# Indirect DMAs with and without a wait for the group two in front: a vision-transformer block with a graph layer, on one core

**Trace summary.** The page is one execution under the profiler, slowest core; times in us unless marked ns, Lnnn a source line. Parts: engine busy times, 40 slices in busy tenths (PEclk is TensorE's granted clock), DMA queues, the critical chain, the costliest instruction groups (busy, mean ns, idle before and its releaser), DMA issues. The chain is left out here.

```text
span 3885.6 us, 29570 instructions
## 1 busy us (share of the span) xinstructions
PE 2057.3 (53%) x8091; PEld 935.4 (24%) x8091; DVE 2236.5 (58%) x3952; ACT 1170.1 (30%) x1736; POOL 2462.9 (63%) x2477
## 2 busy tenths in 40 slices
PE   0453559988876868686765216866854400000035
PEld 0123444333322323232222102322321200000024
DVE  8889997888567676767667645555421020201346
ACT  0120004554543434343433114544653300000001
POOL 1000006777777777777777777777777777777674
PEclk9976778998888989897988558988977755555567
DMA  4110004544434444443432333333332411111133
GB/s 112 25 27 0 1 11 72 100 79 75 72 65 84 74 77 79 76 79 71 78 71 46 57 44 78 80 76 78 95 101 59 140 29 10 28 10 26 40 109 117
DMA packets 651928, 247.86 MB, mean 64 GB/s; under 512 B 552388, under 2 KB 632692, under 8 KB 649332
## 3 DMA queue, kind: packets, MB, share of 16 engines
q1 hardware_dynamic: 573844, 216.69, 23.9%
q0 software_dynamic: 77920, 29.29, 7.3%
HBM read 152.62 MB, written 91.71 MB: 63 GB/s over the span
## 5 line engine op out<-in xcount | busy, mean ns | idle before, releaser
L810 POOL DMA_INDIRECT ring<-table,src_i x2048 | 2021.7, 987 | 631.2 <-issue 516.4
L780 POOL DMA_INDIRECT ring<-keys_d,place x128 | 147.4, 1152 | 621.3 <-DVEq L1299 582.6
L1656 DVE TENSOR_TENSOR_SCAN early_i<-ns,cad,early_i 128x128 f32<-128x128 f32 (+2 forms) x68 | 26.5, 451 | 714.1 <-DMA ring<-table,src_i 714.0
L1026 PE MATMUL ps<-arena 64*128 64x512 f32 x800 | 219.6, 671 | 371.5 <-DMA arena<-xnT 251.0
L921 PE MATMUL ps<-arena,w 64*128 64x448 f32 x896 | 254.7, 648 | 185.0 <-DVE arena L1698 114.3
L1073 PE MATMUL ps<-ident,ends 128*20 128x128 f32 x6 | 1.5, 418 | 589.0 <-DVEq L1895 589.0
L1146 ACT ACTIVATE ex<-ex 128x1024 f32<-128x1024 f32 (+2 forms) x17 | 17.1, 1006 | 805.0 <-DVE ex L1671 805.0
L1223 ACT ACTIVATE arena<-ps,arena 128x1024 f32<-128x1024 f32 x200 | 212.8, 1114 | 116.3 <-PE ps L1026 116.2
L1698 DVE TENSOR_TENSOR arena<-arena,ps 128x448 f32<-128x448 f32 x297 | 172.1, 616 | 115.7 <-ACT ps L1140 115.5
L934 PE MATMUL ps<-arena,w 128*64 128x448 f32 x896 | 216.6, 606 | 39.3 <-issue 39.3
L1140 ACT ACTIVATE ps<-ps,tb 128x448 f32<-128x448 f32 x297 | 169.3, 604 | 210.3 <-PE ps L921 189.6
(11 more groups left out here) (348 smaller groups left out, 4072.8 us busy)
## 6 DMA issues: line engine op xcount, KB each, us to landing
arena<-in_x SPq DMA_DIRECT2D x304, 110.0 KB
ring<-table,src_i POOLq DMA_INDIRECT x2048
partial<-ring SPq DMA_DIRECT2D x15, 1536.0 KB, 6.1
arena<-in_x SPq DMA_DIRECT2D x160, 140.0 KB
outputs_d<-arena SPq DMA_DIRECT2D x32, 512.0 KB
arena<-outputs_d SPq DMA_DIRECT2D x32, 512.0 KB, 5.5
arena<-xnT SPq DMA_DIRECT2D x100, 128.0 KB, 3.1
arena<-h_tok SPq DMA_DIRECT2D x50, 256.0 KB
```

Of the source, the lines that this page charges most:

```text
L810: g.indirect_dma_start(out=ring[k % 2][:, j - FROM[k], :], out_offset=None, in_=table[0:GRAPH_NODES, :], in_offset=off(ap=src_i[:, j:j + 1 ...
L1026: m = mm(hid[ee % 2][:, z * NT:(z + 1) * NT], fw1[lower_upper(z), ee, :], xf[q][lower_upper(z), :], start=True, stop=True)
```

**Old kernel.**

- median of 3 runs: 3891.26 us (3889.42 to 3895.06)
- profiled execution, its own time: 3887.37 us
- its span: 3885.6 us
- mean granted TensorE clock: 0.782
- GpSimd busy: 2462.9 us (63%), 2477 instructions
- VectorE busy: 2236.5 us (58%)
- TensorE busy: 2057.3 us (53%)
- ScalarE busy: 1170.1 us (30%)

**Task.**

```python
def reference(x, cls_tok, ...):
    h = tok(x)          # unfold 3x3 -> relu(t W1 + b1) -> sigmoid(. W2 + b2) -> (t * s) W3 + b3
    h = concatenate([cls_tok, h], axis=1)                 # [16, 3137, 64]
    h = h + attn(layernorm(h))                            # per channel 2x2 linear recurrence over the sequence
    h = h + ffn(layernorm(h))

def ffn(x, edge_index):                                   # the part with indirect DMAs
    hg = (x_flat @ W_gat).reshape(M, 4, 4)
    src = concatenate([edge_index[0], loops])             # 262144 edges among 16384 nodes, and self loops
    dst = concatenate([edge_index[1], loops])
    e = leaky_relu(a_src[src] + a_dst[dst], 0.2)
    ee = exp(e - segment_max(e, dst)[dst])
    alpha = ee / (segment_sum(ee, dst)[dst] + 1e-16)
    agg = segment_sum(hg[src] * alpha[:, :, None], dst) + b_gat
    scores = layernorm(agg).reshape(M, 4, 4).mean(1)
    topk_s, topk_i = top_k(scores, 2); w = softmax(topk_s)
    return sum over 4 experts of gate * (gelu(x @ W1[e] + b1[e]) @ W2[e] + b2[e])
```

**Change tried.** The function that waits (`hold`) goes, and with it every wait of an indirect DMA for the group two in front, in the search, the scatters, the gathers and the last fetch. The waits for data and for free buffers stay. The search counts its first 112 DMAs on one semaphore and its last 16 on the other, and VectorE's two waits follow that.

```diff
-            def hold(done, value):
-
-                pool.wait_ge(done, value)
-                g.nop(nofuse=True)
-
             def group_landed(done, n):
 
-                if n % GROUP == 0 and n >= 2 * GROUP:
-                    m = n // GROUP
-                    hold(done[m % 2], 16 * GROUP * (m // 2))
                 return done[n // GROUP % 2]
 
             def node_group(n, j):
 
-                half = j // GROUP % 2
-                if j % GROUP == 0:
-                    of = n if j - 2 * GROUP >= NODE_BATCHES[n][0] else n - 1
-                    if of >= 0:
-                        hold(nrows[of % 2][half], node_count(of, half, j - GROUP))
-                return nrows[n % 2][half]
+                return nrows[n % 2][j // GROUP % 2]
 
             def gather_group(k, i):
 
-                half = i // GROUP % 2
-                if i % GROUP == 0 and i >= 2 * GROUP:
-                    hold(gath[k % 2][half], (gathered(k) - 16 * SIZES[k]) // 2 + 16 * (i // GROUP // 2 * GROUP))
-                elif i % GROUP == 0 and k:
-                    hold(gath[1 - k % 2][half], gathered(k - 1) // 2)
-                return gath[k % 2][half]
+                return gath[k % 2][i // GROUP % 2]
...
             for k in range(P):
-                done = group_landed(search, k)
+                done = search[int(k >= FIRST_SEARCHED)]
                 g.indirect_dma_start(out=blocks[:, k, :], out_offset=None, in_=keys_d[:, :],
                                      in_offset=off(ap=place[:, k:k + 1], axis=0)).then_inc(done, 16)
...
             def keys_below(k0, k1):
 
-                for done in search:
-                    dve.wait_ge(done, 16 * k1 // 2)
+                dve.wait_ge(search[int(k0 >= FIRST_SEARCHED)], 16 * (k1 - k0))
```

**Effect.** The kernel needs nearly the same time, 0.29% less.

Without the waits the kernel takes 3876.34 us (median of 7 runs, 3872.93 to 3881.57) against 3889.42 us (median of 7, 3881.7 to 3895.06) before: ratio 0.9971, 95% interval 0.9961 to 0.9981. The profiled span fell by 11.3 us, from 3885.6 to 3874.3 us.

A forecast was written before the change was run, and what follows sets the result against it. GpSimd's 2048 gathers were taken to set the end. Late landings gave 5 us, search and node stage 1, at most 6, of which about 3 were counted: 3888 us expected, range 3880 to 3897 us.

The forecast's parts named there:

- GpSimd's stream of gathers sets the end: 2048 gathers on GpSimd take 2652.9 of 3885.6 us; VectorE's last scans wait 714.0 us, so savings come off almost whole.
- as the prediction had it for the search and scatters: Search and node-stage gaps hold at most 0.1 and 0.9 us excess; savings there may be swallowed by later waits.
- the 0.30 us between two gathers is a cost of its own: Before each GpSimd gather, 0.30 us idle is the cost of going between indirect DMAs, and stays without the waits.
- the gain is the excess of the really late landings: At gathers, 359 gaps after landings average 0.320 us against 0.306 us for 1689 others: 5 us to win.
- only about 3 of 6 us would be kept: On GpSimd, about 3 of at most 6 us count, as it may wait inside its instruction for DMA queue room.
- The centre: Time of the kernel before from which the forecast of 3888 us started, with about 3 us of gain counted.
- The strongest way to the other side: More queued gathers delay the front's loads, or descriptor writes grow 20 us: about 3911 us; slower by over 0.2%, chance 0.1.

**Why the prediction was wrong.**

The prediction was 3888 us, 3880 to 3897, most likely no difference. The kernel became 0.29% faster (0.9971, 0.9961 to 0.9981; once more 0.9974). The main cause: in the kernel before, 9 to 13 times in 2048 gathers, the group that a wait asks for lands too late, and GpSimd, whose stream of gathers sets the end, stands still for 0.1 to 2.2 us. Mostly a chunk's 1.5 MB result is being stored at the time: in three profiles 16.1 of the 25.8 us of such waiting came within 10 us of a store, and with each result stored twice it was 29.6 of 32.4 us. Another 8.2 us stood before the first gathers of chunks, where GpSimd started 3.7 us after the landing and not 0.74 us, so that even a landing 2 us after the instruction's end was too late; 1.4 us followed a burst of 512 KB loads. GpSimd's idle time before gathers was 631.2, 635.5 and 631.5 us in three profiles with the waits and 624.2 us in two without them, and also with groups twice as large: 7 to 11 us. Gathers land as late without the waits (up to 6.2 and 6.7 us after their end in two profiles, against 6.1 to 6.7 us in three with them), and then nothing stands still. In five comparisons (the change twice, gathers alone freed, groups of 8, no-operations in place of the waits) the medians fell by 13, 9, 10, 8 and 7 us; what the 13 us hold beyond the idle time is not traced to the change.

- That GpSimd's stream of gathers sets the end and a microsecond saved in it comes off the end: right. With only the gathers' waits removed the kernel took 3876.31 against 3886.8 us. With all waits but theirs removed it took 3887.07 us, no gain, as the prediction had it for the search and scatters.
- That the 0.30 us between two gathers is a cost of its own, and waits on groups that have landed are free: right, where they have landed in time for the start after the wait. With a no-operation left in each wait's place, and equally with twice as large groups that still wait, the gaps held 624.2 us, 0.3048 us each.
- That the gain is the excess of the really late landings: right in the main as a mechanism, mis-sized as a term. The prediction took 5 us from 359 gaps labelled with a landing against the mean of 1689 labelled "issue". That mean, 0.306 us, was itself raised: four of the ten late gaps (1.08, 0.78, 0.48 and 0.54 us) were labelled "issue", and the true floor is 0.3048 us. Against it the same profile gives 7.0 us. A part of the excess did not need a really late landing: before chunks' first gathers, landings of 1.7 to 3.5 us sufficed. And one profile was taken for the mean: with the waits the excess was 7.0, 11.3 and 7.3 us for the kernel before, and 10.2 and 10.3 us with the gathers' waits alone.
- That only about 3 of 6 us would be kept, because GpSimd would wait for room in the DMA queue instead: this step failed outright. Busy time of the gathers was 2021.2 us after and 2021.7 us before, so no wait moved into the instruction. Nor did it move into the gaps, which fell to 624.2 us. This halving, for which no row spoke, put the expected gain under 0.1%; with 7 to 11 us it is 0.18 to 0.29%.
- The centre was 3891.26 us, a median of three runs; four medians of the same kernel in larger sets were 3889.42, 3886.8, 3894.43 and 3886.42 us. The start of the search alone lay between 591.3 and 596.5 us in three executions of one program. With a gain of 8 us off the lower two of these, 3880 us was no safe lower bound. Of the 12 us between 3888 and 3876 us, 2 are the centre and 10 the gain (13 us measured, 3 expected).
- The strongest way to the other side, 20 us slower because more gathers stand in the queues, did not show, not even with each chunk's result stored twice: without waits the idle time stayed at 624.5 us and the kernel took 3891.25 us, against 3920.74 us with them.

The Trainium skill, page "DMA: Bandwidth & Descriptors", section "Queues, rings and completion order", says that a DMA engine takes turns between its queues, and changes only after a whole packet of some 9 to 17 descriptors. The traces do not show turns fine enough to let gathers through a store: behind every one of the 15 stores of 1.5 MB in the kernel before, and in the kernel after, no piece of the gathers' queue starts for 4.2 to 5.7 us, and in that time 112 to 128 of the store's 128 pieces of 12 KB start. Spread evenly that is 8 pieces for each of the 16 engines; whether these form one packet no run here shows. The same page, section "Anatomy of one DMA — SWDGE (gpsimd) path", gives about 2.0 us of fixed cost for a DMA that GpSimd issues, most of it completion. A gather of this case lands 1.4 us after the end of its instruction in the median, so 2.4 us after its start.

**What to carry to other kernels.**

A wait on old DMAs costs nothing as long as they land early enough for the engine to start again in time. So compare the time since the DMA that it asks for (here 5.3 us) with the latest landing beside the large transfers that share the DMA engines (6.7 us) plus the start after it (0.74 us, at some places 3.7 us), and not with the usual landing (1.4 us) or with how often the wait stands in the program. To size its cost from a trace, look at the single gaps over the floor, whatever releaser they are labelled with, and in more than one profile: ten gaps out of 2048 held the whole effect, and the averages by label hid a quarter of it. Looking twice as far in front is worth as much as no wait at all: groups of 8 took 0.9976 of the time before, no waits 0.9971 and 0.9974.

**What the runs showed of the hardware that was not expected.**

- On GpSimd a no-operation between two indirect DMAs, and a wait that is already satisfied, add nothing to the gap: it is 0.30 us with and without (idle time 624.2 us in five profiles of four programs).
- While a 1.5 MB store from SyncE's queue is moved, GpSimd's queue of gathers stands still: no piece of it starts for 4.2 to 5.7 us behind each of the 15 stores in the kernel before. Gathers then land up to 6.7 us after the end of their instruction in the kernel before, where the median is 1.4 us. One store held GpSimd by 0.1 to 2.2 us and not always; two in a row held it by 1.4 to 2.6 us in 15 of 16 gaps behind them.
- After a landing that it had waited for, GpSimd started the next gather 0.74 to 0.75 us later, in each of the 22 gaps over 0.34 us that stand inside a chunk in the three profiles of the kernel before. At the first gather of a chunk it took 3.7 us in all ten such gaps. What the further 3 us are is open.
- The gathers' busy time has levels of its own: 2021.2 and 2029.6 us in two executions of one program, 4 ns per gather. What sets it is open.
